# Chunk A of a gathered x replicated on chip, and the stores of the next chunks issued by ScalarE

## The chip, the cores and the metric

The kernel runs on the 8 cores of one Trainium2 chip, each with its own 64 of the 512 samples. The metric is the device time of the slowest core in microseconds (us). Nothing is exchanged between the cores.

## The reference

A recommendation tower. Each sample gathers one row of 16 floats from each of 32 tables; three layers of compressed interactions follow, and the sums over the 16 dimensions go with a dense context through three dense layers.

```python
e = stack([tbl_f[ids[:, f]] for f in range(32)], axis=1)      # (512, 32, 16)
xk = x0 = e
for W in (W0, W1, W2):                                         # (32, 32, 64), then (32, 64, 64) twice
    xk = relu(einsum('bmd,bhd,mhk->bkd', x0, xk, W))           # (512, 64, 16)
    outs.append(sum(xk, axis=2))
h = concatenate([concatenate(outs, axis=1), dense_ctx], axis=1)   # (512, 208)
h = maximum(h @ W_top1 + b_top1, 0)                            # 512 wide
h = maximum(h @ W_top2 + b_top2, 0)                            # 256 wide
y = h @ W_top3                                                 # (512, 1)
```

All of it is float32.

## The kernel before

A core's 64 samples are split into four chunks A, B, C and D of 16 samples. For a chunk, x is a matrix of 32 features (on partitions) by 256 columns (16 samples x 16 dimensions).

GpSimd gathers the rows of the tables with 16 indirect DMAs, four for a chunk (L275), into `x4[c]`, of 128 partitions x 64 columns: four groups of samples lie side by side in partitions, 32 features each. `places` holds the ids and the first row of each table, and `x4` has its partitions in the order group, feature. Then x must be spread out in three forms:

- `x_right[c]` (128 x 256): in each quarter of 32 partitions a copy of x, begun at another feature (`right_offset`).
- `x_left[c]` (128 x 4 x 256): the other factor of layer 1. Tile 0 is a copy of x begun in each quarter at the feature of `left_offset`, tiles 1 to 3 are made from tile 0 by VectorE's shuffles (`turn_left_factors`, L349).
- `x_bc[c]` (128 x 16 x 256): each feature repeated on 64 partitions, the factor of layers 2 and 3. It comes in four units of four tiles.

All this goes through DRAM for every chunk: `store_x` (L203) writes x4 twice to `x_dram` (two DMAs of 32 KB), `load_x_right` (L194) and `load_staggered` (L209) are four DMAs of 32 KB each, and `load_x_bc(c, u)` (L217) two DMAs of 256 KB for a unit. Only A's x_bc is made on chip, by 16 shuffles of x_right (`spread_features`, L356). SyncE issues all of these in an order written out by hand, except x_right of A, which ScalarE issues; each store waits for the gathers of its chunk, each load for the two stores. An engine's queue works in order, so that a wait holds all that stands behind it.

The arithmetic: a product unit `(layer, c, u)` is a multiplication of 128 x 1024 elements (four tiles), by VectorE (L370, 28 of them) or by GpSimd (L268, 8 of them, always unit 3 of layers 2 and 3). TensorE contracts each unit with its weights in 16 matmuls (`accumulate`, L466), gathering in PSUM over the 4 units of a layer (one in layer 1, with the squares of x_right by ScalarE, L285, and their four matmuls, `start_layer1`). ScalarE takes a layer's result out with Relu: `rectify` into PSUM for VectorE (L291, four instructions) and `rectify_for_gpsimd` into `xk` (L299, four). VectorE sums the results over the 16 dimensions (`sum_dims`, L375, `sum_dims3`, L385). The orders of products on VectorE, GpSimd, TensorE and of the rectifications on ScalarE are written out by hand too; products go through 6 slots of `z` (VectorE) and 3 of `zp` (GpSimd), and a slot comes free when TensorE has used it. At the end the tower of dense layers runs in some 7 us, with its weights loaded behind the last x_bc.

## Time and profile before

| | us |
|---|---|
| median of 3 runs | 95.74 (95.21 to 96.94) |
| the profiled execution | 94.77 |
| its span on the slowest core, core 3 | 92.8 |
| spans of the eight cores | 88.1 to 92.8 |
| busy on core 3: TensorE matmuls, VectorE, GpSimd, ScalarE | 45.4, 49.7, 35.1, 22.7 |
| moved by DMA on core 3 | 10.27 MB, 111 GB/s on the mean |

The time is that of the slowest core. The profile shows one execution; the span runs from the first to the last instruction of a core, and the execution's own time holds about 2 us more. PE is TensorE, DVE VectorE, ACT ScalarE, POOL GpSimd, SP SyncE; a q behind the name is the engine's queue, which issues its DMAs. Time to landing is counted from the start of the issue to the arrival of the last byte.

### The profile page before, as it was taken

How to read it: one execution, taken by the hardware profiler on the slowest of the kernel's cores; microseconds unless marked ns; L12 is line 12 of the kernel's file. 1: busy time of each engine (PE TensorE's matmuls, PEld its weight loads, DVE VectorE, ACT ScalarE, POOL GpSimd, SP SyncE). 2: the span in 40 equal slices, each digit the busy share in tenths (PEclk: the TensorE clock that was granted, in tenths of full speed). 3: DMA queues.
4: the chain of work that ended last, by engine and by line, in shares of the span. 5: the costliest groups of instructions: out<-in, count | busy, mean ns of one | idle time of the engine just before them, and what ended most of it. 6: DMA issues, size and time to landing. Idle time of an engine off the chain costs nothing.

```text
span 92.8 us, 1877 instructions; the slowest of 8 cores (88.1 to 92.8 us)
## 1 busy us (share of the span) xinstructions
PE 45.4 (49%) x632; PEld 40.2 (43%) x632; DVE 49.7 (54%) x109; ACT 22.7 (24%) x80; POOL 35.1 (38%) x29
## 2 busy tenths in 40 slices
PE   0000000028020000029999596069889588999981
PEld 0000000016010000037899484069789378999670
DVE  2020000099437130399963959918199977997330
ACT  1400000010023000013960626970035038202120
POOL 0278877778400000000396000000900999990000
PEclk9999999999999999999999999957999999999999
DMA  0871026740202783266524799999999500000000
GB/s 7 113 229 23 7 35 93 167 129 18 42 8 50 210 220 89 72 196 203 140 52 131 150 258 226 238 230 235 233 209 230 166 0 0 11 0 7 0 0 0
DMA packets 6605, 10.27 MB, mean 111 GB/s; under 512 B 2803, under 2 KB 4468, under 8 KB 6596
## 3 DMA queue, kind: packets, MB, share of 16 engines
q1 hardware_dynamic: 5892, 9.89, 44.2%
q0 software_dynamic: 512, 0.13, 1.6%
q10 hardware_dynamic: 192, 0.13, 0.7%
q8 instruction: 5, 0.08, 0.4%
q14 instruction: 4, 0.03, 0.1%
HBM read 9.89 MB, written 0.26 MB: 109 GB/s over the span
## 4 chain that ended last, share of the span: by engine, by line
SPq 31%; DMA 29%; issue 15%; PE 15%; POOL 6%; DVE 0%; ACT 0%; POOLq 0%; DVEq 0%; ACTq 0%
DMA x_bc<-x_dram 15%; SPq L217 11%; DMA x_dram<-x 10%; PE acc L466 10%; SPq L209 8%; SPq L194 6%; SPq L203 4%; POOL x L275 3%; POOL zp L268 3%; DMA x<-table_dram,rows 2%; DMA places_sb<-places_dram 2%; PE acc L497 2%; PE acc L462 1%; PE right L492 1%; SPq L201 1%
## 5 line engine op out<-in xcount | busy, mean ns | idle before, releaser
L466 PE MATMUL acc<-z,w_sb 128*64 128x128 f32 x448 | 31.8, 302 | 20.0 <-DVE z L370 14.7
L466 PEld LDWEIGHTS acc<-z,w_sb 128*64 128x64 f32 x448 | 28.9, 155 | 22.3 <-issue 22.3
L268 POOL TENSOR_TENSOR zp<-x_bc,xk 128x1024 f32<-128x1024 f32 x8 | 18.7, 2360 | 40.6 <-ACT xk L299 21.2
L370 DVE TENSOR_TENSOR z<-x_bc,right 128x1024 f32<-128x1024 f32 x24 | 28.0, 1215 | 4.5 <-DMA x_bc<-x_dram 3.2
L275 POOL DMA_INDIRECT x<-table_dram,rows x16 | 16.0, 998 | 4.9 <-issue 4.0
L466 PE MATMUL acc<-squares,w_sb 32*64 32x128 f32 x16 | 2.5, 402 | 22.8 <-issue 22.8
L291 ACT ACTIVATE right<-acc 64x128 f32<-64x128 f32 x32 | 8.0, 250 | 21.5 <-PE acc L466 19.8
L349 DVE LOAD_MASK_SELECT x_left<-x_left x12 | 0.2, 13 | 22.4 <-DMA x_left<-x_dram 22.4
L466 PEld LDWEIGHTS acc<-squares,w_sb 32*64 32x64 f32 x16 | 1.1, 182 | 23.6 <-issue 23.6
L285 ACT ACTIVATE squares<-x_right 32x256 f32<-32x256 f32 x4 | 1.7, 416 | 33.9 <-DMA x_right<-x_dram 33.9
L466 PE MATMUL acc<-zp,w_sb 128*64 128x128 f32 x128 | 8.4, 274 | 2.2 <-POOL zp L268 2.2
L299 ACT ACTIVATE xk<-acc 64x128 f32<-64x128 f32 x32 | 8.7, 272 | 0.8
L466 PEld LDWEIGHTS acc<-zp,w_sb 128*64 128x64 f32 x128 | 7.2, 137 | 2.9 <-issue 2.9
L356 DVE STREAM_SHUFFLE x_bc<-x_right 128x256 f32<-128x256 f32 x16 | 5.8, 439 | 0.7 <-issue 0.7
L370 DVE TENSOR_TENSOR z<-x_left,x_right 128x1024 f32<-128x1024 f32 x4 | 4.8, 1218 | 0.1
L349 DVE STREAM_SHUFFLE x_left<-x_left 128x256 f32<-128x256 f32 x12 | 4.5, 440 | 0.0
L375 DVE TENSOR_REDUCE sums<-xk 64x16 f32<-64x256 f32 x8 | 3.3, 412 | 2.1 <-ACT xk L299 1.9
L305 ACT ACTIVATE relu<-acc 64x128 f32<-64x128 f32 x7 | 1.9, 272 | 6.3 <-PE acc L466 6.2
L394 DVE TENSOR_TENSOR w_sb<-w_sb,w0b_sb 128x192 f32<-128x192 f32 (+1 forms) x2 | 0.5, 286 | 4.3 <-DMA w0b_sb<-w0b_dram 4.3
L385 DVE TENSOR_REDUCE sums_ctx<-relu 64x8 f32<-64x128 f32 x8 | 2.0, 272 | 0.6 <-ACT relu L305 0.6
L309 ACT ACT_TABLE_LOAD x1 | 1.3, 1283 | 1.9 <-DVE ones L390 1.9
L451 DVE TENSOR_SCALAR h<-right,bias_sb 128x64 f32<-128x64 f32 x2 | 0.6, 284 | 2.2 <-PE right L555 2.2
(26 smaller groups left out, 11.7 us busy)
## 6 DMA issues: line engine op xcount, KB each, us to landing
x_bc<-x_dram SPq DMA_DIRECT2D x24, 256.0 KB, 6.6
w_sb<-w_dram SPq DMA_DIRECT2D x2, 512.0 KB, 5.3
x_left<-x_dram SPq DMA_DIRECT2D x16, 32.0 KB, 1.9
wt_sb<-wt_dram SPq DMA_DIRECT2D x1, 512.0 KB
x_right<-x_dram SPq DMA_DIRECT2D x12, 32.0 KB, 1.9
x<-table_dram,rows POOLq DMA_INDIRECT x16, 2.3
x_dram<-x SPq DMA_DIRECT2D x8, 32.0 KB
wt1a_sb<-wt_dram SPq DMA_DIRECT2D x1, 256.0 KB
```

Source lines behind the costliest of these rows:

```text
L194: eng.dma_start(x_right[c][q * M:(q + 1) * M, :], rows_from(c, right_offset(q))).then_inc(s_xright[c], 16)
L203: sp.dma_start(x_dram[c, twice].rearrange("m (g n) -> g m n", g=GROUPS), x4[c][:]).then_inc(s_stored[c], 16)
L209: sp.dma_start(x_left[c][q * M:(q + 1) * M, 0, :], rows_from(c, left_offset(q))).then_inc(s_staggered[c], 16)
L217: sp.dma_start(x_bc[c][q * H:(q + 1) * H, tiles(u), :].rearrange("p t n -> p (t n)"), run).then_inc(s_loaded[c, u], 16)
L268: nc.gpsimd.tensor_tensor(z_slot(x), x_bc[c][:, tiles(u), :], for_tiles(xk[layer - 1, c][:]), ALU.mult).then_inc(s_zp[layer, c], 1)
L275: nc.gpsimd.indirect_dma_start(x4[n // PER][:, n % PER * D:(n % PER + 1) * D], None, table, bass.IndirectOffsetOnAxis(rows[:, n:n + 1], ax ...
L291: nc.scalar.activation(xk_psum[layer, c][q * H:(q + 1) * H, half(h)], acc[h * H:(h + 1) * H, c, 0:HALF], ACT.Relu).then_inc(s_xk_psum[laye ...
L299: nc.scalar.activation(xk[layer, c][q * H:(q + 1) * H, half(h)], acc[h * H:(h + 1) * H, c, 0:HALF], ACT.Relu).then_inc(s_xk[layer, c], 1)
L349: nc.vector.stream_shuffle(x_left[c][:, t, :], x_left[c][:, 0, :], [(i + t) % M for i in range(M)]).then_inc(s_turned[c], 1)
L356: nc.vector.stream_shuffle(x_bc[A_][:, t, :], x_right[A_][:], [t] * M).then_inc(s_spread[u], 1)
L370: nc.vector.tensor_tensor(z_slot(x), left, for_tiles(right), ALU.mult).then_inc(s_z[layer, c], 1)
L466: mm = nc.tensor.matmul(acc[h * H:(h + 1) * H, c, 0:HALF], w, z_tile[:, half(h)], start=first, stop=last)
```

## The change

- Chunk A makes no store and no load of its own x. `copy_first_chunk` on ScalarE copies the four groups of x4[A] to the first two quarters of x_right[A] (8 instructions of 32 partitions x 64 columns), `turn_first_chunk` on VectorE fills the other two quarters by 8 shuffles, and `stagger_first_chunk` fills tile 0 of x_left[A] by 16 shuffles. Each waits for the four gathers of A alone.
- ScalarE issues the stores of B and C, and their x_right and x_left loads. SyncE keeps the store and these loads of D, and all x_bc loads.
- The partitions of x4 are in the order feature, group in chunks B, C and D (`starts` and `ids` are laid out so), and the DRAM side of the store is `(m g) n` instead of `g m n`.
- w2 is loaded right behind w1.
- The orders of SyncE's DMAs, of the products and of the rectifications and sums are rewritten.

```diff
-DVE_PRODUCTS = [(1, A_, 0), (1, B_, 0), (1, C_, 0), (2, A_, 0), (2, A_, 1), (2, B_, 0), (2, A_, 2), (2, B_, 1), (2, B_, 2),
-                (1, D_, 0), (2, C_, 0), (3, A_, 0), (2, C_, 1), (3, A_, 1), (2, C_, 2), (2, D_, 0), (3, B_, 0), (2, D_, 1),
-                (3, A_, 2), (2, D_, 2), (3, B_, 1), (3, B_, 2), (3, C_, 0), (3, C_, 1), (3, D_, 0), (3, C_, 2),
-                (3, D_, 1), (3, D_, 2)]
-POOL_PRODUCTS = [(2, A_, 3), (2, B_, 3), (2, C_, 3), (2, D_, 3), (3, A_, 3), (3, B_, 3), (3, C_, 3), (3, D_, 3)]
+DVE_PRODUCTS = [(1, A_, 0), (1, B_, 0), (2, A_, 0), (2, A_, 1), (2, A_, 2), (1, C_, 0), (2, B_, 0), (2, B_, 1),
+                (1, D_, 0), (2, B_, 2), (2, C_, 0), (3, A_, 0), (2, C_, 1), (3, A_, 1), (3, A_, 2), (2, C_, 2),
+                (2, D_, 0), (2, D_, 1), (3, B_, 0), (3, C_, 0), (2, D_, 2), (3, C_, 1), (3, B_, 1), (3, C_, 2),
+                (3, B_, 2), (3, D_, 0), (3, D_, 1), (3, D_, 2)]
+POOL_PRODUCTS = [(2, A_, 3), (2, B_, 3), (2, C_, 3), (3, A_, 3), (3, B_, 3), (2, D_, 3), (3, C_, 3), (3, D_, 3)]
...
+        def wait_x_right(eng, c):
+            eng.wait_ge(s_xright[c], GROUPS * GROUPS if c == A_ else 16 * GROUPS)
+
+        def wait_first_gathered(eng):
+            for n in range(PER):
+                eng.wait_ge(s_gathered[n], 16)
+
+        def group(tile, q, g):
+
+            return tile[q * M:(q + 1) * M, g * COLS:(g + 1) * COLS]
+
         def rows_from(c, row):
             return bass.AP(x_dram.tensor, x_dram[c].offset + row * N, [[N, M], [1, N]])
+
+        def store_x(eng, c):
+
+            for n in range(c * PER, (c + 1) * PER):
+                eng.wait_ge(s_gathered[n], 16)
+            for twice in range(2):
+                eng.dma_start(x_dram[c, twice].rearrange("m (g n) -> (m g) n", g=GROUPS), x4[c][:]
+                              ).then_inc(s_stored[c], 16)
+
+        def load_staggered(eng, c):
+            eng.wait_ge(s_stored[c], 16 * 2)
+            for q in range(GROUPS):
+                eng.dma_start(x_left[c][q * M:(q + 1) * M, 0, :], rows_from(c, left_offset(q))
+                              ).then_inc(s_staggered[c], 16)
...
             sp.dma_start(w1_sb[:], w1).then_inc(s_w[1], 16)
-            store_x(A_)
-            load_staggered(A_)
             sp.dma_start(w2_sb[:], w2).then_inc(s_w[2], 16)
-            store_x(B_)
-            load_x_right(sp, B_)
-            load_staggered(B_)
             load_x_bc(B_, 0)
-            store_x(C_)
+            load_x_bc(B_, 2)
+            load_x_bc(C_, 2)
+            store_x(sp, D_)
             load_x_bc(B_, 1)
-            load_staggered(C_)
-            load_x_right(sp, C_)
-            load_x_bc(B_, 2)
-            store_x(D_)
+            load_staggered(sp, D_)
+            load_x_right(sp, D_)
             load_x_bc(B_, 3)
-            load_x_right(sp, D_)
-            load_staggered(D_)
             load_x_bc(C_, 0)
             load_x_bc(C_, 1)
-            load_x_bc(C_, 2)
+            load_x_bc(C_, 3)
             load_x_bc(D_, 0)
-            load_x_bc(C_, 3)
             load_x_bc(D_, 1)
             load_x_bc(D_, 2)
             load_x_bc(D_, 3)
...
+            def copy_first_chunk():
+                wait_first_gathered(act)
+                for q in range(GROUPS // 2):
+                    for g in range(GROUPS):
+                        nc.scalar.activation(group(x_right[A_], q, g), x4[A_][g * M:(g + 1) * M, :], ACT.Copy
+                                             ).then_inc(s_xright[A_], 1)
+
             def square(c):
-                act.wait_ge(s_xright[c], 16 * GROUPS)
+                wait_x_right(act, c)
...
-            load_x_right(act, A_)
+            copy_first_chunk()
             square(A_)
+            store_x(act, B_)
+            load_x_right(act, B_)
+            store_x(act, C_)
+            load_staggered(act, B_)
             square(B_)
+            load_staggered(act, C_)
             rectify(1, A_)
+            load_x_right(act, C_)
+            rectify_for_gpsimd(1, A_)
             square(C_)
             rectify(1, B_)
-            rectify_for_gpsimd(1, A_)
             rectify_for_gpsimd(1, B_)
+            square(D_)
             rectify(1, C_)
-            square(D_)
+            rectify_for_gpsimd(1, C_)
             rectify(2, A_)
-            rectify_for_gpsimd(1, C_)
+            rectify(1, D_)
+            rectify_for_gpsimd(2, A_)
+            rectify_for_gpsimd(1, D_)
+            rectify_for_gpsimd(2, B_)
             rectify(2, B_)
-            rectify(1, D_)
-            rectify_for_gpsimd(1, D_)
-            rectify_for_gpsimd(2, A_)
-            rectify_for_gpsimd(2, B_)
             rectify(2, C_)
             rectify_for_gpsimd(2, C_)
...
+            def stagger_first_chunk():
+                wait_first_gathered(dve)
+                for q in range(GROUPS):
+                    for g in range(GROUPS):
+                        nc.vector.stream_shuffle(group(x_left[A_][:, 0, :], q, g), x4[A_][g * M:(g + 1) * M, :],
+                                                 [(i + left_offset(q)) % M for i in range(M)]
+                                                 ).then_inc(s_staggered[A_], 1)
+
+            def turn_first_chunk():
+                wait_first_gathered(dve)
+                for q in range(GROUPS // 2, GROUPS):
+                    for g in range(GROUPS):
+                        nc.vector.stream_shuffle(group(x_right[A_], q, g), x4[A_][g * M:(g + 1) * M, :],
+                                                 [(i + right_offset(q)) % M for i in range(M)]
+                                                 ).then_inc(s_xright[A_], 1)
+
             def turn_left_factors(c):
-                dve.wait_ge(s_staggered[c], 16 * GROUPS)
+                dve.wait_ge(s_staggered[c], GROUPS * GROUPS if c == A_ else 16 * GROUPS)
...
+            turn_first_chunk()
+            stagger_first_chunk()
             turn_left_factors(A_)
             multiply((1, A_, 0))
             spread_features(2)
             spread_features(3)
+            spread_features(0)
             spread_features(1)
-            spread_features(0)
             turn_left_factors(B_)
+            multiply((1, B_, 0))
+            multiply((2, A_, 0))
             turn_left_factors(C_)
-            multiply((1, B_, 0))
+            multiply((2, A_, 1))
+            multiply((2, A_, 2))
             multiply((1, C_, 0))
-            multiply((2, A_, 0))
-            multiply((2, A_, 1))
             multiply((2, B_, 0))
-            multiply((2, A_, 2))
+            turn_left_factors(D_)
             multiply((2, B_, 1))
-            turn_left_factors(D_)
+            multiply((1, D_, 0))
             multiply((2, B_, 2))
-            multiply((1, D_, 0))
             multiply((2, C_, 0))
             multiply((3, A_, 0))
             multiply((2, C_, 1))
             multiply((3, A_, 1))
+            multiply((3, A_, 2))
             multiply((2, C_, 2))
-            sum_dims(2, B_)
             multiply((2, D_, 0))
+            sum_dims(1, B_)
+            multiply((2, D_, 1))
             multiply((3, B_, 0))
-            multiply((2, D_, 1))
-            multiply((3, A_, 2))
+            sum_dims(1, A_)
+            multiply((3, C_, 0))
             multiply((2, D_, 2))
+            multiply((3, C_, 1))
             multiply((3, B_, 1))
+            multiply((3, C_, 2))
+            sum_dims(2, A_)
             multiply((3, B_, 2))
-            multiply((3, C_, 0))
-            sum_dims(2, A_)
-            multiply((3, C_, 1))
             multiply((3, D_, 0))
-            multiply((3, C_, 2))
-            sum_dims(1, D_)
             multiply((3, D_, 1))
+            sum_dims(2, D_)
+            sum_dims(2, C_)
             multiply((3, D_, 2))
             sum_dims3(B_)
-            sum_dims(1, A_)
+            sum_dims(1, C_)
+            sum_dims(1, D_)
             sum_dims3(A_)
-            sum_dims(2, D_)
-            sum_dims(1, C_)
-            sum_dims(2, C_)
-            sum_dims(1, B_)
+            sum_dims(2, B_)
             sum_dims3(C_)
...
-            start_layer1(C_)
-            accumulate((1, C_, 0))
             pe.wait_ge(s_w[1], 16)
             accumulate((2, A_, 0))
             accumulate((2, A_, 1))
+            start_layer1(C_)
+            accumulate((2, A_, 2))
+            accumulate((1, C_, 0))
             accumulate((2, B_, 0))
-            accumulate((2, A_, 2))
+            accumulate((2, A_, 3))
+            start_layer1(D_)
             accumulate((2, B_, 1))
-            accumulate((2, A_, 3))
+            accumulate((1, D_, 0))
             accumulate((2, B_, 2))
-            start_layer1(D_)
-            accumulate((1, D_, 0))
+            accumulate((2, C_, 0))
             accumulate((2, B_, 3))
-            accumulate((2, C_, 0))
             pe.wait_ge(s_w[2], 16)
             accumulate((3, A_, 0))
             accumulate((2, C_, 1))
             accumulate((3, A_, 1))
+            accumulate((3, A_, 2))
             accumulate((2, C_, 2))
             accumulate((2, D_, 0))
             accumulate((2, C_, 3))
+            accumulate((2, D_, 1))
+            accumulate((3, A_, 3))
             accumulate((3, B_, 0))
-            accumulate((2, D_, 1))
-            accumulate((3, A_, 2))
+            accumulate((3, C_, 0))
             accumulate((2, D_, 2))
+            accumulate((3, C_, 1))
+            accumulate((2, D_, 3))
             accumulate((3, B_, 1))
-            accumulate((2, D_, 3))
-            accumulate((3, C_, 0))
-            accumulate((3, A_, 3))
+            accumulate((3, C_, 2))
             accumulate((3, B_, 2))
             accumulate((3, D_, 0))
             accumulate((3, B_, 3))
-            accumulate((3, C_, 1))
             accumulate((3, D_, 1))
-            accumulate((3, C_, 2))
             accumulate((3, D_, 2))
             accumulate((3, C_, 3))
             accumulate((3, D_, 3))
...
-    starts = np.broadcast_to(np.tile(starts, GROUPS)[:, None], (P, GATHERS))
+
+    starts = np.stack([np.tile(starts, GROUPS)] * PER + [np.repeat(starts, GROUPS)] * (GATHERS - PER), axis=1)
 
     ids = []
     for core in np.asarray(inputs["ids"]).reshape(NCORES, B, M):
         chunks = core.reshape(len(CHUNKS), GROUPS, PER, M)
-        ids.append(chunks.transpose(1, 3, 0, 2).reshape(P, GATHERS))
+        ids.append(np.concatenate([chunks[0].transpose(0, 2, 1).reshape(P, PER),
+                                   chunks[1:].transpose(3, 1, 0, 2).reshape(P, GATHERS - PER)], axis=1))
```

## Rows read from the trace of the kernel before

**Rows 1.** The cores: us from first to last instruction, granted TensorE clock.

```profile
core 3: 92.8 us, clock 0.982
...
core 7: 88.7 us, clock 0.962
```

**Rows 2.** The chain that ended last, page part 4: share of the span.

```profile
SPq 31%; DMA 29%; issue 15%; PE 15%; POOL 6%; DVE 0%; ACT 0%; POOLq 0%; DVEq 0%; ACTq 0%
```

**Rows 3.** Timeline, SyncE's queue: start us, us, issues, count.

```profile
10.48 1.24 SPq L203 DMA_DIRECT2D x_dram<-x  x2
...
17.94 2.90 SPq L203 DMA_DIRECT2D x_dram<-x  x2
...
23.04 4.37 SPq L194 DMA_DIRECT2D x_right<-x_dram  x4
...
27.43 1.67 SPq L209 DMA_DIRECT2D x_left<-x_dram  x4
...
30.60 1.16 SPq L203 DMA_DIRECT2D x_dram<-x  x2
...
40.26 1.16 SPq L203 DMA_DIRECT2D x_dram<-x  x2
...
48.54 9.95 SPq L217 DMA_DIRECT2D x_bc<-x_dram  x16
```

**Rows 4.** The chain in order of time: start us, us, what.

```profile
8.16 2.25 DMA x<-table_dram,rows
...
11.20 2.17 DMA x_dram<-x
...
31.21 4.00 DMA x_dram<-x
...
57.91 13.94 DMA x_bc<-x_dram
...
76.86 8.97 PE acc L466 x160
```

**Rows 5.** Timeline, VectorE's products; in brackets the idle time before.

```profile
19.91 1.23 DVE L370 TENSOR_TENSOR z<-x_left,x_right 128x1024 f32<-128x1024 f32 x1
...
39.72 2.35 DVE L370 TENSOR_TENSOR z<-x_left,x_right 128x1024 f32<-128x1024 f32 x2
...
54.56 5.77 DVE L370 TENSOR_TENSOR z<-x_bc,right 128x1024 f32<-128x1024 f32 x5 [0.93 <-DMA x_bc<-x_dram]
```

**Rows 6.** Timeline, GpSimd's gathers and its last products.

```profile
13.02 0.94 POOL L275 DMA_INDIRECT x<-table_dram,rows  x1 [0.27 <-issue]
...
17.87 0.94 POOL L275 DMA_INDIRECT x<-table_dram,rows  x1 [0.27 <-issue]
...
23.43 0.94 POOL L275 DMA_INDIRECT x<-table_dram,rows  x1 [0.27 <-issue]
...
72.04 11.66 POOL L268 TENSOR_TENSOR zp<-x_bc,xk 128x1024 f32<-128x1024 f32 x5 [4.63 <-DMA x_bc<-x_dram]
```

**Rows 7.** Groups by form: busy us, mean ns, idle before and releasers.

```profile
L299 ACT ACTIVATE xk<-acc 64x128 f32<-64x128 f32 x32 | 8.7, 272 | 0.8
...
L356 DVE STREAM_SHUFFLE x_bc<-x_right 128x256 f32<-128x256 f32 x16 | 5.8, 439 | 0.7 <-issue 0.7
...
L375 DVE TENSOR_REDUCE sums<-xk 64x16 f32<-64x256 f32 x8 | 3.3, 412 | 2.1 <-ACT xk L299 1.9
...
L285 ACT ACTIVATE squares<-x_right 32x256 f32<-32x256 f32 x4 | 1.7, 416 | 33.9 <-DMA x_right<-x_dram 33.9
```

**Rows 8.** Timeline, TensorE's first product after its long idle time.

```profile
41.08 1.98 PE L466 MATMUL acc<-z,w_sb 128*64 128x128 f32 x16 [13.68 <-DVE z L370]
```

**Rows 9.** DMA issues, page part 6: count, KB each, us to landing.

```profile
w_sb<-w_dram SPq DMA_DIRECT2D x2, 512.0 KB, 5.3
x_left<-x_dram SPq DMA_DIRECT2D x16, 32.0 KB, 1.9
```

**Rows 10.** Windows: busy us by engine, granted clock, DMA share, GB/s.

```profile
55.00:60.00 5.00, 2.10 (x36) 1.64 (x30) 5.00 (x5) 3.29 (x13) 0.00 (x0) 1.00 1.03 232
```

More of the change, by code:

```diff
@@ L197, in _ @@
         def _(sp):
-            def store_x(c):
-                for n in range(c * PER, (c + 1) * PER):
-                    sp.wait_ge(s_gathered[n], 16)
-                for twice in range(2):
-                    sp.dma_start(x_dram[c, twice].rearrange("m (g n) -> g m n", g=GROUPS), x4[c][:]
-                                 ).then_inc(s_stored[c], 16)
-            def load_staggered(c):
-                sp.wait_ge(s_stored[c], 16 * 2)
-                for q in range(GROUPS):
-                    sp.dma_start(x_left[c][q * M:(q + 1) * M, 0, :], rows_from(c, left_offset(q))
-                                 ).then_inc(s_staggered[c], 16)
             def load_x_bc(c, u):
@@ L352, in spread_features @@
             def spread_features(u):
-                dve.wait_ge(s_xright[A_], 16 * GROUPS)
+                wait_x_right(dve, A_)
                 for t in range(u * TILES, (u + 1) * TILES):
@@ L361, in multiply @@
                 if layer == 1:
-                    dve.wait_ge(s_xright[c], 16 * GROUPS)
+                    wait_x_right(dve, c)
                     dve.wait_ge(s_turned[c], L1_TILES - 1)
```

## Prediction

> **What bounds the kernel now.** I read first the spans of the cores: core 3 is the slowest with 92.8 us, core 7 takes 88.7 [rows 1]. Then the chain that ended last [rows 2]: SyncE's queue holds 31% of it, DMA 29%, TensorE 15%. VectorE, which does most of the arithmetic, holds nothing, although it is busy for half the span. So the kernel is bound by when x gets to where it is needed, and mostly by one engine issuing DMAs one after another.
>
> The queue in order of time shows how [rows 3]. SyncE stores A at 10.48, B at 17.94, C at 30.60 and D at 40.26, and between them stand the loads of the chunk before. The last gather of D is issued at 23.43 and lands 2.3 later, at 25.7 [rows 4, 6]; its store begins 14.5 us after that, because SyncE is busy or stands in front of another chunk's wait. Only at 48.54 does the uninterrupted run of 8 x_bc loads (16 DMAs) begin. Its last pair is issued at 57.91 and lands at 71.85 [rows 4]. GpSimd then does 5 products (72.04 to 83.7) [rows 6], TensorE runs 160 matmuls without a gap until 85.83 [rows 4], and 7.0 us of tower follow until 92.8. VectorE's view shows the same from the other side: the first product of A at 19.91, that of B, together with C's, only at 39.72 [rows 5].
>
> **The change part by part.** The profiled execution took 94.77 us around a span of 92.8, so 1.97 lie around the span; the median of the runs is 95.74, 0.97 above that execution. I walk the new order through the old durations.
>
> *Gathers.* GpSimd's 16 gathers are unmoved: the last of A, B, C, D are issued at 8.16, 13.02, 17.87 and 23.43 [rows 4, 6], and at 2.3 each they land at 10.4, 15.3, 20.2 and 25.7. w2 (512 KB, 5.3 us to landing [rows 9]) now goes out at the start, right behind w1 and beside them. I charge A 0.5 us (bounds 0 and 5.3, if a gather stood behind all of w2; nearer 0, since w1, of the same size, was in flight over the first gathers and the last of A still landed 2.25 after its start). A is on chip at 10.9. The new order of rows in B, C and D costs nothing: as many rows of the same size.
>
> *A without a store or load.* VectorE runs 8 + 16 shuffles of 32 partitions x 64 columns. A shuffle of 256 columns costs 5.8/16 = 0.36 in a row [rows 7]; ScalarE's rows at 128 and 256 columns (0.272, 0.416) give 1.13 ns a column; 192 columns fewer would leave 0.36 - 0.22 = 0.14. Bounds: 0.09 (a quarter) and 0.36 (no gain from narrowness). I take 0.14, so 24 cost 3.4 us (2.2 to 8.6). ScalarE's 8 copies: 0.272 - 0.07 = 0.20 each, 1.6 us (up to 2.2 at 0.272), beside VectorE's. So 10.9 + 3.4 = 14.3, three turns 1.1 and a pass through the semaphore 0.2: A's first product at 15.6 instead of 19.91. The 16 spreads then end at 15.6 + 1.15 + 5.8 = 22.6. That is not yet time off the end: VectorE next waits for B until 25.1 (below). The cover is 2.5 us; with shuffles at 0.36 it would be overdrawn by 2.8, and the whole chain behind it would begin that much later, before the gaps at 39 to 50 take it up again.
>
> The Trainium skill, page "VectorE: DVE Perf Modes", section "The TRN2 errata", says that many small instructions each expose a fixed latency that one large one pays once, and puts it near 150 cycles of the 0.96 GHz engine for a single operation. An estimate by it is 0.22 us a shuffle, 5.4 for the 24; this speaks against cutting A's copies into 32-partition pieces, and it would eat 2.0 of the 2.5 us of cover and leave the end where it is.
>
> *ScalarE's queue.* It stores B when its gathers land, at 15.3: two DMAs in 1.24 [rows 3], landed 2.17 after the second's start [rows 4], at 18.1. x_right of B is issued 18.1 to 19.9 (1.8 for 4, as in [rows 3] at 27.43 for x_left). C's gathers are in at 20.2: store to 21.4, landed at 20.8 + 4.0 = 24.8. I take the dearest landing seen for a store with x_bc loads in flight [rows 4], not 2.17, as B's loads 0 and 2 are in flight. x_left of B is issued 21.4 to 23.2, landed 1.9 later [rows 9], 25.1. x_left of C 24.8 to 26.6, landed 28.5. Behind those waits is queued rectify(1, A): TensorE could have released it before 20, and it runs at 26.6 to 27.7 (4 x 0.27). Who waits for that is VectorE's (2, A, 0), but VectorE has B's turns and product until 27.5, so it costs about 0.2. x_right of C 27.7 to 29.5, landed 31.4.
>
> *SyncE's queue.* Loads 0 and 2 of B go at 18.1 to 20.7. Then it stands before C's load 2 for C's store: 24.8 to 26.1. Store of D 26.1 to 27.3, landed 26.7 + 4.0 = 30.7 (bound below: 2.17, so 1.8 earlier). Load 1 of B to 28.5. x_left and x_right of D 30.7 to 34.2, the last landed at 36.1. At 34.2 starts a run of 8 x_bc loads with the weights of the tower behind it, exactly what started at 48.54 before. That run took 71.85 - 48.54 = 23.3 us to its last landing. The DMA engines were full in it (share 1.03 at 55 to 60 [rows 10]), so it will not be quicker: last landing at 57.5, not 71.85. This is the step that brings the time: 14.3 us.
>
> The Trainium skill, page "DMA: Bandwidth & Descriptors", says in "Why a DMA increments its semaphore by 16 and not by 1" that a copy is split over the largest number of engines up to 16 that divides the slowest dimension of both of its sides. The old store has 4 groups there, the new one 128 rows, so by it a store goes over 16 engines instead of 4. The trace agrees so far as a store of 32 KB lands in 2.17 us [rows 4] and a load of 32 KB in 1.9 [rows 9]. An estimate by that rule, the load's 1.9, would bring each store 0.3 us sooner and the end with it.
>
> *VectorE after that.* Turn B 25.1 to 26.3, (1,B,0) to 27.5, (2,A,0), turn C, two more of A, (1,C,0) 32.3 to 33.4, (2,B,0), turn D 35.7, (2,B,1), (1,D,0), (2,B,2) to 39.2, at 5.77/5 = 1.154 a product [rows 5]. Now it waits for landings. The first load of the old run was there at 54.5 [rows 5], the last at 71.85: 2.48 apart. In the new run: B3 40.2, C0 42.7, C1 45.2, C3 47.6, D0 50.1, D1 52.6, D2 55.1, D3 57.5. So (2,C,0) starts at 42.7, (2,D,0) at 50.1, and (2,D,1) ends at 53.8. Behind it stand 10 products and 4 reductions (0.41 [rows 7]) until the last product: 11.5 + 1.6, so 66.9. xk of layer 2 of D does not delay it: GpSimd's (2,D,3) is done at 57.5 + 2.36 = 59.9, TensorE and ScalarE need 0.9 + 1.1, so 61.9, and (3,D,0) comes at 62.7. GpSimd has 3 products after D3's landing, not 5, and ends at 65.4. TensorE has (3,D,2), (3,C,3), (3,D,3) left at 66.9: 3 x 0.897 (8.97/10 [rows 4]), 69.6. The tower's 7.0 is unchanged: span 76.6. What is late next is VectorE, no longer a transfer.
>
> *One allowance.* On core 3, between 17.9 and 27.4, each DMA took 0.73 or more instead of 0.42 to 0.6 to issue [rows 3] (2.90 for two, 4.37 for four). It is not in my walk. The same stretch now holds 14 DMA issues of ScalarE: 0.27 x 14 = 3.8 us at most; core 3 against core 7 is 4.1 [rows 1]. ScalarE also stands idle before 15.3 and 18.1, where delay is hidden, so I add a quarter, 0.9. Span 77.5; 1.97 around it gives 79.5, against 94.77; 0.97 to stand at the median: 80.4 against 95.74.
>
> **The rivals.**
> *The store chain is late.* SyncE stands for C's store, which ScalarE issues behind B's loads. If both engines go at 0.73 through that stretch and gathers slip, the run starts 4 us later, the end too: 84.4, to 87 with dear shuffles. For: the slow stretch and C's 4.0 us landing. Against: D's gathers (25.7) gate that point anyhow, with 1 us of cover.
> *The waits on landings vanish.* Stores at 1.9 to 2.17, run of eight from 32.4 and its first loads landing sooner as C2 and B2 are ahead: VectorE ends 3.5 earlier, 77.
> *The transfers do not follow.* Weights and x_bc of 8 cores crowd a shorter stretch. At 29 us for the run, D3 is at 63.2 and the 20.8 us that stood behind it (71.85 to 92.8) shrink by at most 4.7 (two products of GpSimd less): 63.2 + 16.3 to 20.9, time 82.4 to 87.
> *It gives nothing, as transfers bound it anyway.* Against: between 48.54 and the store of D nothing needed 14.5 us but the queue. I give it 0.03, time 95.
> *Slower: TensorE's clock.* At 41.08 a product of 16 matmuls took 1.98 us instead of 0.90 [rows 8]; the pace of the lower of its two levels, 1.2 GHz, though the granted clock reads 1.00 there, after 13.7 us of idleness. If a denser kernel kept TensorE there from 41 on, some 27 products would take 53 us: 94 + 7 + 3 = 104. It decides from the point where a product costs TensorE more than VectorE's 1.15. Against: once products follow one another the old trace runs at 0.897 [rows 4], and the new order has shorter idle times.
>
> **How the numbers follow.** Forecast 80.4 with its own range 78 to 83: 0.50. Store chain late, 83 to 87: 0.22. Waits vanish, 76 to 78: 0.14. Transfers do not follow: 0.08. Gives nothing: 0.03. Slower by the clock: 0.02; 0.01 for the rest. 8 in 10 hold from 76 to 87. A few per cent is what the measurement tells from no change, 2% by the bound: faster by over 2% 0.95, within 0.03, slower 0.02.
>
> **What would show it.** Right: the run of eight begins near 34 on SyncE, D3 lands near 57 to 58, VectorE's first product is at 15 to 16, B's near 26, and VectorE, not SyncE's queue, holds the chain from about 53 on. Shuffles of 64 columns start 0.14 apart. Wrong: C's store landing after 27, ScalarE's DMA issues at 0.73, shuffles at 0.3, a run of eight that takes over 25 us, or TensorE at 1.2 us a product late in the span.

## The result, and the profile after

The changed kernel takes 92.45 us (92.04 to 92.78, 4 runs) against 96.34 us (95.21 to 97.48, 4 runs) of the kernel before beside it: ratio 0.968, interval 0.959 to 0.977. It is faster, by 3.9 us instead of the 15.3 forecast, and lies outside the range of 76 to 87. Some executions, whatever the kernel, take some per cent longer with a lower clock on one group of four cores: the ratios in this document are formed without them, the medians in us hold them too.

Spans of the profiled execution by core, die 0 being cores 0 to 3 and die 1 cores 4 to 7, and behind the dots the two medians of the kernel before:

```profile
core 3: 91.1 us, clock 0.981
core 4: 81.6 us, clock 0.992
core 6: 86.1 us, clock 0.954
die 0 (median of its cores): 90.0 us, clock 0.980
die 1 (median of its cores): 84.0 us, clock 0.986
...
die 0 (median of its cores): 92.2 us, clock 0.972
die 1 (median of its cores): 89.9 us, clock 0.953
```

So there are two stories: cores 4 to 7 gained 5.9 us at the median (2.0 on core 6 to 9.4 on core 4), cores 0 to 3 gained 2.2, and the slowest core is the time. Core 4 is the quickest of the eight; core 6 is the slowest of its die. The page of core 3: first the shares of the chain that ended last (compare [rows 2]), then groups (busy, mean ns | idle before and its releaser), then a row of DMA issues (median us to landing).

```profile
PE 43%; issue 27%; DVE 17%; DMA 7%; POOL 1%; ACT 1%; DVEq 0%; ACTq 0%; POOLq 0%
...
L366 DVE STREAM_SHUFFLE x_left<-x 32x64 f32<-32x64 f32 x16 | 3.5, 218 | 13.6 <-issue 13.1
...
L290 ACT ACTIVATE x_right<-x 32x64 f32<-32x64 f32 x8 | 2.0, 254 | 7.4 <-DMA x<-table_dram,rows 7.2
...
x_bc<-x_dram SPq DMA_DIRECT2D x24, 256.0 KB, 7.5
```

SyncE's queue and DMA, 60% of the old chain, hold 7% now: that part of the aim was reached. In their place stands "issue", time in which an engine waits for nothing that the profile shows. 13.1 us of it stand before `stagger_first_chunk`'s 16 small shuffles, which are only 3.5 us of work. VectorE's timeline on core 3 shows those that were held, each of seven with its wait in brackets:

```profile
12.85 0.21 DVE L366 STREAM_SHUFFLE x_left<-x 32x64 f32<-32x64 f32 x1
14.34 0.21 DVE L366 STREAM_SHUFFLE x_left<-x 32x64 f32<-32x64 f32 x1 [1.27 <-issue]
16.52 0.21 DVE L366 STREAM_SHUFFLE x_left<-x 32x64 f32<-32x64 f32 x1 [1.97 <-issue]
18.73 0.22 DVE L366 STREAM_SHUFFLE x_left<-x 32x64 f32<-32x64 f32 x1 [1.99 <-issue]
21.64 0.22 DVE L366 STREAM_SHUFFLE x_left<-x 32x64 f32<-32x64 f32 x1 [2.69 <-issue]
24.55 0.22 DVE L366 STREAM_SHUFFLE x_left<-x 32x64 f32<-32x64 f32 x1 [2.69 <-issue]
26.74 0.22 DVE L366 STREAM_SHUFFLE x_left<-x 32x64 f32<-32x64 f32 x1 [1.97 <-issue]
27.48 0.22 DVE L366 STREAM_SHUFFLE x_left<-x 32x64 f32<-32x64 f32 x1 [0.53 <-issue]
...
31.12 1.23 DVE L402 TENSOR_TENSOR z<-x_left,x_right 128x1024 f32<-128x1024 f32 x1
```

and on core 4:

```profile
16.05 0.22 DVE L366 STREAM_SHUFFLE x_left<-x 32x64 f32<-32x64 f32 x1
16.31 0.22 DVE L366 STREAM_SHUFFLE x_left<-x 32x64 f32<-32x64 f32 x1
...
17.90 1.23 DVE L402 TENSOR_TENSOR z<-x_left,x_right 128x1024 f32<-128x1024 f32 x1
...
43.06 3.39 DVE L402 TENSOR_TENSOR z<-x_left,x_right 128x1024 f32<-128x1024 f32 x1
```

Free, the shuffles stand 0.256 apart; held, they start on a grid of some 0.73 us, one to four steps each, until 27.5. A's first product is at 31.12 on core 3 (30.27, 31.42, 29.90 on cores 0 to 2) and at 17.9 to 18.7 on cores 4 to 7; before, it was at 19.91 [rows 5]. I call this stretch the hold.

The second difference is in how late the chunks behind A get through. The chain of core 4 (start us, us, what), beside [rows 3, 4], and behind it that of core 6 with SyncE's run of eight loads there:

```profile
17.87 5.14 DMA x<-table_dram,rows
23.46 4.29 DMA x_dram<-x
29.58 4.19 DMA x_dram<-x
37.59 0.45 SPq L228
...
21.70 9.21 DMA x_dram<-x
...
40.70 11.64 SPq L228 DMA_DIRECT2D x_bc<-x_dram  x16
```

On core 4 C's last gather was issued at the old time, 17.87, but landed 5.14 later instead of the 2.3 I had charged; then came two stores (C, D) of 4.2 to 4.3. On core 6 it is C's store, issued at 21.70, that took 9.21. The run of eight x_bc loads begins at 37.59 on core 4, 40.41 on core 3 and 40.70 on core 6, not at 34.2.

### The profile page after: what moved, and what is told of

Same layout as the page of the kernel before. It is cut to its first block, busy times and chain, and to the rows that moved or that the text cites. A ratio compares the mean times of both kernels' runs of the same rounds, so it can differ in the third digit from the quotient of the medians.

```text
span 91.1 us, 1929 instructions; the slowest of 8 cores (81.6 to 91.1 us)
## 1 busy us (share of the span) xinstructions
PE 44.8 (49%) x632; PEld 40.6 (45%) x632; DVE 56.0 (61%) x157; ACT 24.7 (27%) x88; POOL 35.3 (39%) x29
## 4 chain that ended last, share of the span: by engine, by line
PE 43%; issue 27%; DVE 17%; DMA 7%; POOL 1%; ACT 1%; DVEq 0%; ACTq 0%; POOLq 0%
PE acc L500 38%; DVE x_bc L388 5%; DMA x<-table_dram,rows 5%; DVE z L402 5%; DVE x_left L366 3%; DVE x_left L381 2%; DMA places_sb<-places_dram 2%; PE acc L531 2%; POOL x L278 1%; DVE x_right L374 1%; PE acc L496 1%; PE right L526 1%; ACT right L301 1%; PE right L589 1%; DVE h L489 0%
## 5 line engine op out<-in xcount | busy, mean ns | idle before, releaser
L271 POOL TENSOR_TENSOR zp<-x_bc,xk 128x1024 f32<-128x1024 f32 x8 | 19.6, 2457 | 39.3 <-ACT xk L309 22.5
L278 POOL DMA_INDIRECT x<-table_dram,rows x16 | 15.3, 955 | 4.9 <-issue 4.1
L366 DVE STREAM_SHUFFLE x_left<-x 32x64 f32<-32x64 f32 x16 | 3.5, 218 | 13.6 <-issue 13.1
L500 PE MATMUL acc<-zp,w_sb 128*64 128x128 f32 x128 | 9.9, 292 | 2.2 <-issue 2.2
L500 PEld LDWEIGHTS acc<-zp,w_sb 128*64 128x64 f32 x128 | 8.6, 149 | 2.5 <-issue 2.5
L402 DVE TENSOR_TENSOR z<-x_left,x_right 128x1024 f32<-128x1024 f32 x4 | 6.8, 1692 | 0.2
L295 ACT ACTIVATE squares<-x_right 32x256 f32<-32x256 f32 x4 | 1.7, 415 | 15.7 <-DMA x_right<-x_dram 15.6
L290 ACT ACTIVATE x_right<-x 32x64 f32<-32x64 f32 x8 | 2.0, 254 | 7.4 <-DMA x<-table_dram,rows 7.2
(31 smaller groups left out, 15.6 us busy)
```

The costliest lines, as they stand in the source:

```text
L271: nc.gpsimd.tensor_tensor(z_slot(x), x_bc[c][:, tiles(u), :], for_tiles(xk[layer - 1, c][:]), ALU.mult).then_inc(s_zp[layer, c], 1)
L278: nc.gpsimd.indirect_dma_start(x4[n // PER][:, n % PER * D:(n % PER + 1) * D], None, table, bass.IndirectOffsetOnAxis(rows[:, n:n + 1], ax ...
L290: nc.scalar.activation(group(x_right[A_], q, g), x4[A_][g * M:(g + 1) * M, :], ACT.Copy).then_inc(s_xright[A_], 1)
L366: nc.vector.stream_shuffle(group(x_left[A_][:, 0, :], q, g), x4[A_][g * M:(g + 1) * M, :], [(i + left_offset(q)) % M for i in range(M)]).t ...
L402: nc.vector.tensor_tensor(z_slot(x), left, for_tiles(right), ALU.mult).then_inc(s_z[layer, c], 1)
L500: mm = nc.tensor.matmul(acc[h * H:(h + 1) * H, c, 0:HALF], w, z_tile[:, half(h)], start=first, stop=last)
```

## The experiments

Each ratio is to runs of the kernel before on the same chip beside it; where an interval is given, it is that of the ratio, and from kernel 9 on there is none. Kernels 1 to 4 ran side by side, then 5 to 8, then 9 to 11, then 12 to 14.

**1. Fewer, wider shuffles.** ScalarE copies A into all four columns of x_right's first 64 partitions as before; VectorE makes the rest from it in 6 shuffles of 32 x 256 instead of 24 of 32 x 64.

```diff
-for q in range(GROUPS):
-    for g in range(GROUPS):
-        nc.vector.stream_shuffle(group(x_left[A_][:, 0, :], q, g), x4[A_][g * M:(g + 1) * M, :], ...)
+for q in (2, 3, 0, 1):
+    nc.vector.stream_shuffle(x_left[A_][q * M:(q + 1) * M, 0, :], x_right[A_][q * M:(q + 1) * M, :], ...)
```

> The changed kernel, but VectorE fills chunk A's tiles with 6 shuffles of 32 partitions x 256 columns (2 for x_right, 4 for tile 0 of x_left, both made from the quarters already there) in place of 24 of 32 x 64; ScalarE's 8 copies stay. Theory 1, the number of steps: on cores 0 to 3 every step of a queue costs about 0.73 us or a multiple from 13 to 27.4, so 18 instructions fewer bring A's first product from 30 or 31 to 14 to 17 there, and those cores from 88 to 91 down to the 82 to 86 of cores 4 to 7; the run gives 86 to 88. Theory 2, the transfer chain: the gathers and stores behind the early x_bc loads set the end on all cores, the shuffles are covered; the time stays within 1 us of 92.4 and A's product alone moves. Theory 3, the gathers of GpSimd stop VectorE whatever it does: A's product stays at 27 or later on cores 0 to 3.

Measured: 89.26 us, ratio 0.942 (0.921 to 0.964), 1 us above what I expected. A's first product at 16.30 on core 3, and the dies are level (medians 86.0 and 86.5). The hold is still there, but falls on the 16 spreads, where it is hidden behind the wait for B (B's product at 32.43 instead of 39.00):

```profile
DVE x_bc L395 <- issue: 7.2, 8, 1.4
```

**2. The shuffles alone.** The kernel before, with 16 dead shuffles of 32 x 64 behind A's gathers, and nothing else of the change.

```diff
+for q in range(GROUPS):
+    for g in range(GROUPS):
+        nc.vector.stream_shuffle(spare[q * M:(q + 1) * M, g * COLS:(g + 1) * COLS], x4[A_][...], ...)
 turn_left_factors(A_)
```

> The kernel before, with 16 more shuffles of 32 x 64 on VectorE into a tile nobody reads, behind the gathers of chunk A, where VectorE stood idle until 18.7. Theory 1 (steps cost 0.73 or a multiple from 13 or 16 to 27 on cores 0 to 3): they end at 15 on cores 4 to 7 and cost nothing; on cores 0 to 3 they end after 25, A's first product goes from 19 to 20 to 26 to 30. The end moves little there, 0 to 2 us, since x_bc of B, C and D sets it: 95 to 98. Theory 2: they end at 15 to 16 on all cores. Theory 3 (gathers of GpSimd stop VectorE): they stall on all eight cores alike.

Measured: 97.94 us, ratio 1.042 (1.015 to 1.070). They are 3.8 us of work on core 4, in time that VectorE waited anyway, and cost 4% through the hold on cores 0 to 3. Core 3:

```profile
13.74 0.22 DVE L401 STREAM_SHUFFLE spare<-x 32x64 f32<-32x64 f32 x1
14.72 0.22 DVE L401 STREAM_SHUFFLE spare<-x 32x64 f32<-32x64 f32 x1 [0.77 <-issue]
...
22.04 0.44 DVE L350 STREAM_SHUFFLE x_left<-x_left 128x256 f32<-128x256 f32 x1 [3.31 <-issue]
...
26.51 1.22 DVE L371 TENSOR_TENSOR z<-x_left,x_right 128x1024 f32<-128x1024 f32 x1 [3.34 <-issue]
```

On core 4 that product is at 18.75. This kernel has no store on ScalarE and no x_bc load beside the gathers, so neither makes the hold.

**3. The other half alone.** The changed kernel's orders and ScalarE's stores, but A through DRAM as before, without a copy or small shuffle; SyncE loads A's x_left behind w2.

```diff
-copy_first_chunk()
+store_x(act, A_)
+load_x_right(act, A_)
```

> The changed kernel with chunk A through DRAM again: ScalarE stores A and loads its x_right, SyncE loads its x_left, no copies and no small shuffles; the stores of B and C by ScalarE and all new orders stay. It measures the replication on chip alone. Theory 1: cores 0 to 3 lose the 13 us stall of VectorE, A's first product comes at 18 to 20 on all cores, and the run is faster than the changed kernel, 87 to 90. Theory 2: A's x competes with w2 and B's store, nothing else moves, 92 to 94. A third way: ScalarE and SyncE meet the stretch with 12 more DMA issues, so B and C are stored later and it is 94 to 97.

Measured: 88.34 us, ratio 0.938 (0.918 to 0.959), A's product at 19.12 on core 3. The half of the change that the forecast gave 4 us of VectorE's start brings nothing; without it the kernel is 3% faster. The dies are level here too (medians 85.1 and 84.9, against 90.0 and 84.0). This and kernel 1 still lie above the 76 to 87 of the forecast: the small shuffles are not all that was missed.

**4. No x_bc load beside the gathers.** Kernel 1, with the loads 0 and 2 of B and 2 of C moved behind D's store on SyncE.

> The kernel with 6 shuffles, and x_bc loads 0 and 2 of B and 2 of C issued only behind the store of D. Theory 2, early x_bc loads hold up gathers and stores (5.1 to 8.0 us to landing instead of 2.3): the gathers of C and D land in 2.3 to 3, D's store goes at about 26 instead of 29 to 31, B's first product comes at about 27 instead of 31 to 33. The end depends on 11 loads that now start at 27: last landing 58 to 62, so the run is between 2 us faster and 2 us slower than the one with 6 shuffles alone. Rival, the landings are slow whatever is in flight: gathers of C still take 5 us or more and the run is 3 to 5 us slower than with 6 shuffles alone, as the loads start later for nothing.

Measured: 88.8 us, ratio 0.939 (0.911 to 0.967). Core 4, its DMA issues from 12 to 30 us (median us to landing), a window, and SyncE's queue:

```profile
x<-table_dram,rows POOLq DMA_INDIRECT x10, 2.5
x_dram<-x ACTq DMA_DIRECT2D x4, 32.0 KB, 1.6
...
30.00:62.00 32.00, 23.65 (x326) 21.68 (x323) 21.14 (x27) 12.88 (x49) 11.72 (x5) 0.89 0.99 215
...
26.15 0.80 SPq L213 DMA_DIRECT2D x_dram<-x  x2
...
33.13 15.13 SPq L234 DMA_DIRECT2D x_bc<-x_dram  x22
```

The gathers land in 2.5 and stores in 1.6, D is stored at 26.15, as the forecast had it. Of the five gathers from 18.5 us on the median landing on core 4 is 2.5, against 5.6 in the changed kernel. The time is that of kernel 1: the loads moved out of the gathers' way must be moved later, and the DMA engines are then full from 30 to 62 us. What is gained at one end is paid at the other.

**5. Less to load.** Kernel 4, with B's x_bc made by 16 shuffles of VectorE (2.1 MB less of loads), half of them ahead of B's turns.

> The kernel with 6 shuffles and x_bc behind D's store, and x_bc of chunk B made by 16 shuffles of VectorE too, so 2.1 MB of loads go (8 of 24 DMAs). If the transfers bound the kernel once chunk A is quick: the last landing of x_bc comes some 8 us sooner than its 62 to 64, VectorE's idle time of 9 us between 36 and 62 takes up 5.5 us of shuffles, and the run is 3 to 6 us faster than with 6 shuffles and x_bc behind D: 83 to 86. Rival, VectorE bounds it: 16 shuffles more make it 2 to 5 us slower, 91 to 94. Rival, ScalarE's and TensorE's chain behind layer 2 of D is what counts: within 1 us.

Measured: 89.91 us, ratio 0.924 (0.896 to 0.952), not the 83 to 86 expected. Cores 4 to 7 come to 79.0 to 80.1, from 83.0 to 85.5 in kernel 4: there the transfers were the bound. Cores 0 to 3 stay at 83.4 to 86.4, with 5.5 us of hold at the spreads of core 0.

**6. Gathers 6 us later.** The changed kernel, with GpSimd's gathers held until w1 and w2 have landed.

```diff
 pool.wait_ge(s_ids, 16)
+pool.wait_ge(s_w[1], 16)
+pool.wait_ge(s_w[2], 16)
```

> The changed kernel with GpSimd's gathers held until w1 and w2 have landed, some 6 us later. It asks what the stretch in which each step costs 0.73 us on cores 0 to 3 hangs on. If on the gathers (GpSimd writes descriptors and the table rows come in): it ends 6 us later too, near 33. If on the time since the start alone: it still ends at 26.5 to 27.6, and VectorE's shuffles, which begin at 17 now, run free from there on, so that A's first product comes at 29 to 31 as before although the gathers come 6 us later.

Measured: 97.69 us in its one run. Core 3:

```profile
19.50 0.21 DVE L368 STREAM_SHUFFLE x_left<-x 32x64 f32<-32x64 f32 x1
23.25 0.22 DVE L368 STREAM_SHUFFLE x_left<-x 32x64 f32<-32x64 f32 x1 [2.67 <-issue]
...
33.49 0.22 DVE L368 STREAM_SHUFFLE x_left<-x 32x64 f32<-32x64 f32 x1 [0.54 <-issue]
```

The hold moved with the gathers, from 13 to 27.5 to 19.7 to 33.5. So it hangs on them, and not on the weights' loads, which were over.

**7. ScalarE's issuing undone.** Kernel 1, with SyncE issuing the stores of B and C and their loads.

> The kernel with 6 shuffles, but SyncE issues the stores of B and C and their x_right and x_left loads, and ScalarE none. It takes the ScalarE part of the change back. If ScalarE's issuing saves issue time only, and waits for gathers and landings order it anyway: 88 to 91, within 2 us of the kernel with 6 shuffles (89.3). If a queue of its own brings stores through faster, B and C are stored 3 us later and it is 91 to 94. A gain is possible too: ScalarE no longer holds rectify(1, A) behind C's store, and B's x_bc loads no longer go out before C's gathers have landed, 86 to 88.

Measured: 94.52 us, ratio 0.981 (0.953 to 1.009), against 0.942 (0.921 to 0.964) of kernel 1. On core 3 B and C are stored no later (15.35 and 24.82; 15.68 and 25.30 in kernel 1), against what I expected, but D at 35.59 instead of 31.07. A second queue for x is worth some 4%, though the two intervals overlap. It is the one part of the change whose removal took the gain away; the new orders and the early loads of w2 were not taken back by themselves.

**8. The changed kernel again**, unedited, beside 5 to 7.

> The changed kernel itself, unedited, beside the others on the same chip. All theories: 91.5 to 93.5, cores 0 to 3 at 87 to 91.5 and cores 4 to 7 at 81 to 87, with A's first product after 28 on cores 0 to 3.

Measured: 93.86 us, ratio 0.978 (0.960 to 0.997). Cores 0 to 3 take 89.6 to 91.8 and cores 4 to 7 85.4 to 89.1 in the profile, the latter beyond the 81 to 87 expected: how far the dies lie apart differs from execution to execution, A's product at 29.85 to 32.22 on cores 0 to 3 does not.

**9. All later gathers behind A.** The changed kernel, with the gathers of B, C and D issued only once A's last turn is done.

```diff
 for n in range(GATHERS):
+    if n == PER:
+        pool.wait_ge(s_turned[A_], L1_TILES - 1)
     nc.gpsimd.indirect_dma_start(...)
```

> The changed kernel, but GpSimd issues the 12 gathers of B, C and D only once A's last turn is done. Theory (the stretch in which each shuffle of cores 0 to 3 is held needs gathers under way): A's 16 small shuffles stand 0.25 to 0.3 us apart on all cores, A's first product at 16.5 to 18 on cores 0 to 3 too, and the stretch moves behind it, to the 16 spreads of A (17 to 30); B's gathers land some 6 us later than in the changed kernel, so the time is 93 to 98. Rival (the stretch belongs to the first 27 us or to VectorE's reading of what the gathers wrote, whatever is under way): the small shuffles are held as before, A's first product at 26 or later on cores 0 to 3.

Measured: 99.71 us against 97.33, ratio 1.049, beyond what I expected (93 to 98). The small shuffles are free on every core, A's product at 18.00 to 18.93. But the hold did not come back at A's spreads, as I had expected: on core 3 the last of them starts at 24.58, unheld, with 5 gathers of the new row issued (18.95 to 24.23). So gathers under way aren't enough. In every profile with a hold the first instruction that VectorE was held at came when GpSimd had issued seven to sixteen gathers in an unbroken row: seven or eight with the small shuffles, twelve or more with the wide ones.

**10 and 11. Towards a better kernel.** Kernel 5 with B's first 8 spreads behind B's first product; and the same orders with A through DRAM.

> The kernel with B spread on chip, with B's first 8 spreads moved from ahead of B's turns to behind B's first product, so that on cores 0 to 3 they no longer stand in the stretch up to 27 us. Theory (what is left on cores 0 to 3 is the held shuffles): B's product 30 instead of 33 on core 0, time ratio to the kernel before 0.90 to 0.93, a little under that kernel's 0.924. Rival (work of VectorE bounds it, its order is indifferent): 0.92 to 0.94.

> A through DRAM as in the kernel before, stores on ScalarE, the first x_bc load behind D's store, and B spread on chip behind B's first product. Theory (the small shuffles are what cores 0 to 3 pay for, and the bound behind them is the x_bc loads, now 2.1 MB fewer): A's product 18.7 to 19.1 on all cores, B's at 30 to 32 on cores 0 to 3, last landing of x_bc near 58, time ratio 0.89 to 0.92. Rival (loads no longer bound it and VectorE's work does): equal to the kernel with A through DRAM alone, 0.93 to 0.94.

Measured: 87.76 and 92.30 us against 97.33, ratios 0.915 (one execution) and 0.965. The first is in line with its expectation. The second missed it: its cores 1 and 3 take 90.5 and 90.0; on core 3 ScalarE issues C's store at 26.51 (21.11 in the first) and B's product comes at 35.31. A's store and loads stand ahead of B's in its queue, and I don't know what else holds those two cores.

**12 to 14. A pause after eight gathers.** The wait of 9 at n == 2 * PER: in kernel 10, and in the changed kernel; beside them kernel 10 again.

> The kernel with B spread on chip and late, plus a pause: GpSimd issues the 8 gathers of C and D only once A's last turn is done (near 15.3 instead of 13.2). In all profiles so far no instruction of VectorE on cores 0 to 3 was held before GpSimd had issued some 8 gathers in a row. Theory (the stretch needs a long unbroken row of gathers): A's 16 spreads (17 to 23) are not held, B's product comes at 27 on cores 0 to 3 as on cores 4 to 7, D is stored 2 us later, and the spans of cores 0 to 3 come down to those of 4 to 7, 80 to 83; ratio 0.87 to 0.90. Rival (it needs gathers under way, however many in a row): spreads held from 19 to 29 as without the pause, span 85 to 87, ratio 0.91 to 0.93.

> The changed kernel with that pause alone. Theory (a long row of gathers): A's 16 small shuffles on cores 0 to 3 are held for at most 2 us around 13 to 15, A's first product at 18 to 20 instead of 30 to 31.4, its spreads free up to 26; D's gathers 5 us later, near 29, D stored at 32 to 34; the time is equal to the changed kernel's or up to 3% less, as the run of loads starts later. Rival (gathers under way, however many): the small shuffles are free once the 8 gathers have landed, and the hold comes back with C's gathers at the spreads, 19 to 27, A's first product at 18 to 20 all the same, B's at 37 or later.

> The kernel with B spread on chip and late, unedited, beside the two others: 0.89 to 0.91 of the kernel before, cores 0 to 3 at 83 to 86, cores 4 to 7 near 80.

Measured, against 96.77 us: 85.63 us (85.43 to 86.3, 4 runs), 91.44 and 87.91. The ratios are 0.905 for 12 and 0.945 for 13 (one execution); 14 gives none. The medians of the dies, kernel 10 first, then kernel 12:

```profile
die 0 (median of its cores): 84.3 us, clock 0.989
die 1 (median of its cores): 80.6 us, clock 0.997
...
die 0 (median of its cores): 82.6 us, clock 1.000
die 1 (median of its cores): 83.0 us, clock 1.000
```

The dies are level, but from both sides: with the pause cores 0 to 3 are 1.7 us quicker and cores 4 to 7 2.4 us slower. A's spreads run unheld on all cores (17.60 to 22.75 on core 3). All four executions with the pause lie below all ten without it (86.64 and more, 10 and 14 together), so a wait of 3.4 us in GpSimd most likely makes the kernel faster, though D is stored 3 us later (29.06 against 25.95); by how much is less sure, 1.2% against the best of the ten. With the same pause in the changed kernel two of core 3's small shuffles are held, the last at 16.10, and A's product is at 21.01 instead of 31.12:

```profile
13.91 0.22 DVE L368 STREAM_SHUFFLE x_left<-x 32x64 f32<-32x64 f32 x1 [0.75 <-issue]
16.10 0.21 DVE L368 STREAM_SHUFFLE x_left<-x 32x64 f32<-32x64 f32 x1 [1.98 <-issue]
```

It begins with the eighth gather (13.23) and is over some 3 us behind it, as it is over 4 to 5 us behind the last in the changed kernel and in 6. Kernel 12 came out just above the expected 0.87 to 0.90, 13 as expected; A's product on cores 0 to 3 of 13 (20.2 to 21.2) came up to 1.2 us later than the 18 to 20 expected, and B's in 12 at 28.5 to 30.0, not 27, as its chunk waits for x_left. Kernel 12 beats both kernels: 9.5% under the one before.

## Why the prediction was wrong

*A without a store or load: the first of two steps that failed.* Forecast: shuffles 0.14 apart (bounds 0.09 and 0.36), 3.4 us for 24, A's first product at 15.6, spreads done at 22.6. Measured where nothing holds them: 0.218 each and 0.256 apart, A's product at 17.90. The size was wrong by nearly half, since I scaled with the columns what is mostly a fixed cost (0.218 for 64 columns, 0.44 for 256). The estimate of 0.22 a shuffle from the 150 cycles of the Trainium skill ("VectorE: DVE Perf Modes", "The TRN2 errata"), which I had made and not used, agrees with the trace. That would have been harmless. On cores 0 to 3 the same step took 13.1 us more, and the bounds did not hold it.

*The allowance.* I had seen the stretch, between 17.9 and 27.4 on core 3 [rows 3], and taken it for something of the issuing of DMAs: 0.9 us. It holds VectorE's instructions too: in the kernel before 2.7 us at core 3's spreads, in three waits, of which the group's row shows 0.7 [rows 7]; I passed over it.

```profile
23.80 0.44 DVE L356 STREAM_SHUFFLE x_bc<-x_right 128x256 f32<-128x256 f32 x1
25.23 0.01 DVE L356 LOAD_MASK_SELECT x_bc<-x_right  x1 [0.99 <-issue]
25.96 0.44 DVE L356 STREAM_SHUFFLE x_bc<-x_right 128x256 f32<-128x256 f32 x1 [0.71 <-issue]
27.43 0.01 DVE L356 LOAD_MASK_SELECT x_bc<-x_right  x1 [1.04 <-issue]
```

Kernel 2 shows what I should have priced: 16 cheap instructions in the stretch. Behind it VectorE works on core 3 of the changed kernel from 31.12 to 64.05 with no wait, so no landing is in core 3's chain. But from 42.25 on the chain is TensorE's, with two idle times in it:

```profile
42.25 12.22 PE acc L500 x168
...
55.67 1.72 issue
57.39 6.88 PE acc L500 x122
64.27 2.25 issue
```

*ScalarE's queue and SyncE's: B as forecast, C late, the second step that failed.* B is stored at 15.3 to 16.4. But the early x_bc loads overlap C's and D's gathers and C's store. I charged the store 4.0 for that: it took 4.29 on core 4, 6.85 on core 5, 8.32 on core 7 and 9.21 on core 6. And I left the gathers at 2.3: C's last took 5.14 on core 4, D's four 4.71 to 7.63. Kernel 4 takes those loads away: gathers land in 2.5 and stores in 1.6. So the run of eight begins at 37.59 to 41.02 on the eight cores, 3.4 to 6.8 us late. The rival of a late store chain had this end (4 us), and put it down to the pace of issue and gathers that slip. The Trainium skill, "DMA: Bandwidth & Descriptors", "Queues, rings and completion order", says that each DMA engine takes the queues in turn, a packet at a time; by that a queue of ScalarE's own doesn't keep its transfers clear of SyncE's, and the traces agree (4.29 to 9.21 beside SyncE's early loads, 1.6 without them in kernel 4).

*The run of eight: right in length, late in time.* On core 4 from 37.59 to 60.96, 23.4 us (forecast 23.3), 3.4 later than forecast; on core 6 from 40.70 to 63.72, 23.0 us, 6.2 late at its end. *Behind the last landing* 20.7 us were left on core 4 and 22.4 on core 6, not 19.1.

*TensorE's clock*: little of it. On core 3 it is granted in full from 30 to 65 and falls to 0.72 from 65 to 70 and 0.94 from 70 to 75, with TensorE behind the two idle times at 55.67 and 64.27. There two products started 1.55 and 1.70 apart instead of 0.89, some 1.5 us; the rival at 104 had no support.

So of the 14.5 us between the forecast span of 76.6 (before the allowance) and core 3's 91.1, 9.5 are what core 6, the slowest of its die, missed too, without a hold: 6.2 from C's gathers and store, 3.3 behind the landing. The other 5.0 are by which core 3 is behind core 6; in the other three executions this distance is 3.6 to 5.6. That the held small shuffles make it kernels 1 and 3 show, in which they are not held or not there and the dies are level. Not all of it is the hold itself: core 3 is behind core 4 by 5.9 at B's product (39.00 against 33.08) and by 9.4 at the last (79.62 against 70.20), and between the two lie TensorE's idle times, 3.97 together, which core 4 does not have. What the hold is made of stays open.

## What to carry to other kernels

Price a change on every group of cores and take the slowest, and look in its trace of before for a stretch in which one engine's instructions start on a coarse grid: whatever is moved into it pays a step for each instruction, so move few and large ones, or none. Loads that are brought forward beside small latency-bound transfers delay these even from another queue (here a store of 32 KB by up to 7 us). Moving the loads away gained nothing by itself, as the DMA engines were full behind; loading 2.1 MB less brought cores 4 to 7 down by some 5 us. A short pause in the producer need not cost anything: here 3.4 us of waiting in GpSimd's gathers came with a time 1.0 us below the best execution without it.

## What the hardware showed unexpectedly

The hold: VectorE, on cores 0 to 3 and in none of the sixteen profiles on cores 4 to 7, starts instructions on steps of some 0.73 us while GpSimd's gathers run in an unbroken row, until 3 to 5 us behind the last (on core 3 2.7 us in the kernel before, 13.1 in the changed one, none with a pause after eight in kernel 12). SyncE's issues show the step in the kernel before [rows 3], ScalarE's only in part: amid VectorE's hold in the changed kernel four of them start at 19.29 and take the usual 0.44 each.

What sets it off is not shown. Seven gathers or more had always been issued, but that is not the condition: in the kernel before core 3's VectorE starts twelve wide shuffles unheld from 18.68 to 23.80, when twelve to sixteen gathers had been issued in a row. A rival that nothing here tried is that VectorE works off a store of instructions that is filled more slowly meanwhile. For it speaks that the first wait of over 0.35 us comes after 21 to 36 of VectorE's instructions since the first gather (mask loads counted) in every profile that has one, and that each step then stands before a single instruction or two. Why those cores, and what is shared, stays open.

The first-layer product of D on core 4 takes 3.39 us instead of 1.23. It starts at 43.06, and GpSimd multiplies from 43.02:

```profile
43.02 2.35 POOL L271 TENSOR_TENSOR zp<-x_bc,xk 128x1024 f32<-128x1024 f32 x1 [6.30 <-DMA x_bc<-x_dram]
```

2.31 us up to GpSimd's end and 1.08 of its own make 3.39. B's product on core 3 (39.00, 3.10) lies beside GpSimd's from 38.69 to 41.03 in the same way. Products whose one operand is in PSUM (`right`) keep 1.21 beside the same GpSimd work (core 3, from 53.86 on). The Trainium skill, "SBUF — State Buffer", "SBUF: two separate sides", says that VectorE with two SBUF inputs and a GpSimd operation that reads SBUF lock each other out for a whole instruction; the trace agrees.

TensorE stood 1.72 and 2.25 us in "issue" at 55.67 and 64.27 on core 3, and in the same way twice on each of cores 0 to 2 (1.27 to 1.54, then 2.25 to 2.52). On core 3 a packet of 16 KB of instructions is under way just before each, from 54.64 and from 63.90, with the DMA engines full around them (share 1.05 from 54 to 56 and 0.91 from 63 to 65). That TensorE waits for it is likely, but wasn't tried.
